# A convolution's two difference filters, each made of three filters over a quarter of the columns, and the order of the work around them

## The edit

Both difference filters are split once more in the same way. Filter `s` (0: even outputs, 9 taps; 1: odd outputs, 8 taps) works on the columns `hd[:, s]`. With those parted into even and odd ones, it becomes a filter of summed neighbouring taps (`tap4T`) over the odd ones, which serves both halves of its outputs, and two filters over second differences (`dd`, made by GpSimd in three more operations). That makes 26 matmuls of 4 x 32 columns in place of 17 of 4 x 64: 14 for the even outputs (5, 4 and 5), and 12 for the odd ones (4, 4 and 4), in the order of the list `FILTERS`. The second differences go into the four quarters of `bC`, the summed ones into half of `bA`, for which the first of them waits until ScalarE has copied `xnT` out of that bank. VectorE joins them in three operations in place of one. Apart from that, the order of the pieces is another on each engine, and the table `TAIL` is gone: the last quads run in the general order, with pieces left out whose quad doesn't exist.

```diff
@@ -42,6 +42,7 @@
 PAD = TAPS // 2
 PAIRS = TAPS // 2
 HALF = N // 2
+QUARTER = N // 4
 H1 = 4
 D1 = D // H1
 H2 = 8
@@ -62,288 +63,58 @@
 ORDERS = {
     "PE": [
-        ("l0_sum", 2, 8), ("l2_output", 5, 0), ("l2_weights", 5, 2, 0), ("l0_conv", 2, 12), ("l0_conv", 2, 13),
-        ("l0_conv", 2, 14), ("l2_weights", 5, 2, 1), ("l2_output_back", 5, 0), ("l0_conv", 2, 15), ("l0_conv", 2, 16),
...
+        ("l0_conv", 2, 16), ("l1_turn", 3, 1), ("l2_weights", 5, 0, 1), ("l0_sum", 2, 8), ("l1_output", 3, 1),
+        ("l2_weights", 5, 1, 0), ("l1_logits", 3, 2), ("l0_conv", 2, 17), ("l2_weights", 5, 1, 1),
+        ("l2_output", 5, 0), ("l2_weights", 5, 2, 0), ("l0_conv", 2, 18), ("l0_conv", 2, 19), ("l2_weights", 5, 2, 1),
+        ("l3_transposes", 6), ("l0_conv", 2, 20), ("l2_output_back", 5, 0), ("l0_conv", 2, 21), ("l0_conv", 2, 22),
+        ("l0_conv", 2, 23), ("l0_conv", 2, 24), ("l0_conv", 2, 25), ("l2_output_turn", 5, 0), ("l2_weights", 5, 3, 0),
...
     "DVE": [
-        ("l3_logits", 6), ("l2_norm", 5), ("l1_scores", 2), ("l2_project", 3), ("l0_messages", 1),
...
+        ("l1_scores", 2), ("l0_messages", 1), ("l2_norm", 5), ("l2_project", 3), ("l3_weights", 6),
...
+        ("l1_output_back", 2), ("l0_apply", 1), ("l2_output", 4, 3), ("l1_norm", 2), ("l3_logits", 5),
...
     "SP": [
-        ("l2_fetch", 5), ("l2_rows", 5), ("l2_parts", 4), ("l0_transposes", 1), ("l3_close", 8),
-    ],
-}
-TAIL = {
-    "PE": [
-        ("l2_output", -7, 0), ("l2_weights", -7, 2, 0), ("l0_sum", -4, 8), ("l0_conv", -4, 12),
-        ("l2_weights", -7, 2, 1), ("l2_output_back", -7, 0), ("l0_conv", -4, 13), ("l0_conv", -4, 14),
...
+        ("l3_close", 8), ("l2_fetch", 5), ("l2_rows", 5), ("l2_parts", 4), ("l0_transposes", 1),
     ],
 }
@@ -388,6 +159,8 @@
         maskraw = sb("maskraw", [GRAPHS, N])
         w2T = sb("w2T", [128, 20, 128])
         tap2T = sb("tap2T", [128, PAIRS, 128])
+        tap4T = sb("tap4T", [128, PAIRS // 2, 2, 128])
+        dd = sb("dd", [128, 2, 2, QUAD, HALF // 2 + PAD // 2])
         gateT = sb("gateT", [128, 9, 128])
         wseT = sb("wseT", [128, 128])
         nodeT = sb("nodeT", [128, GRAPHS])
@@ -508,7 +281,7 @@
         res = sb("res", [128, QUAD, 128])
 
         names = """w_in c_in col_in pool_c prep_ps prep_a prep_d late_in late_ps late_d
-            x0_in adj0_in x0T_ps adj0T_ps x0T_r adj0T_r mask_r h1_ps h1_r s_ps sa_r sb_r msg_ps msgb_r msg_r dist_ps ea_r hd_r sum_ps xs_r
+            x0_in adj0_in x0T_ps adj0T_ps x0T_r adj0T_r mask_r h1_ps h1_r s_ps sa_r sb_r msg_ps msgb_r msg_r dist_ps ea_r hd_r dd_r sum_ps xs_r xt_r
             aT_r xn_ps xn_r c2_ps xcb_r xc_r ghn_ps r_ps r_r r1_r t_r z_ps z_r gin_ps u_r n_r d_r sT_r e_r y0_r
             y0T_ps x1_r x1T_ps x1T_r ejs_r ej3_r ejT_ps ejT_r h1n_ps h1x_r z1_ps zl_r
             nm1_r p1_r p1T_ps p1T_r u1_ps u1s_r u1n_ps rc1_r o1_r y1_r
@@ -559,11 +332,15 @@
         LAST = QUADS + DEPTH - 1
 
         def run(engine, eng, pieces):
-            tail = [(name, QUADS + q, *more) for name, q, *more in TAIL[engine]]
-            middle = [(name, t - behind, *more) for t in range(LAST) for name, behind, *more in ORDERS[engine]
-                      if 0 <= t - behind < QUADS]
-            for name, q, *more in [piece for piece in middle if piece not in tail] + tail:
-                pieces[name](q, *more)
+
+            def step(t):
+                for name, behind, *more in ORDERS[engine]:
+                    q = t - behind
+                    if 0 <= q < QUADS:
+                        pieces[name](q, *more)
+
+            for t in range(LAST):
+                step(t)
 
 
         turn_qk = nc.dram_tensor("turn_qk", (2, 3, D2 * H2, QUAD * 128), BF16, kind="Internal").ap()
@@ -730,6 +507,14 @@
                 g_.tensor_tensor(hd[:, 0, :, :], h1[:, 0, :, :], h1[:, 1, :, :], ALU.subtract).then_inc(S["hd_r"], 1)
                 g_.tensor_tensor(hd[:, 1, :, 0:HALF + PAD - 1], h1[:, 0, :, 1:HALF + PAD], h1[:, 1, :, 0:HALF + PAD - 1],
                                  ALU.subtract).then_inc(S["hd_r"], 1)
+                gp.wait_ge(S["hd_r"], nth(q, 2, 2))
+                L = QUARTER + PAD // 2 - 1
+                halves = hd.rearrange("p s g (t f) -> p (s g) t f", f=2)
+                for f in range(2):
+                    g_.tensor_tensor(dd[:, f, :, :, 0:L].rearrange("p s g t -> p (s g) t"), halves[:, :, f:f + L, 0], halves[:, :, 0:L, 1],
+                                     ALU.subtract).then_inc(S["dd_r"], 1)
+                g_.tensor_tensor(dd[:, 0, 0, :, L:L + 1], halves[:, 0:QUAD, L:L + 1, 0], halves[:, 0:QUAD, L:L + 1, 1],
+                                 ALU.subtract).then_inc(S["dd_r"], 1)
 
             def l0_distances(q):
 
@@ -832,8 +617,10 @@
                     last = mm(bA[:, g, :], msg[:, g, :], aT[:, g, :], start=True, stop=True)
                 last.then_inc(S["xn_ps"], 1)
 
-            even, odd = (bC[:, :, :].rearrange("p g n -> p (g n)")[:, QUAD * HALF * i:QUAD * HALF * (i + 1)].rearrange("p (g n) -> p g n", g=QUAD)
-                         for i in range(2))
+            rest = bC[:, :, :].rearrange("p g n -> p (g n)").rearrange("p (f s g r) -> p f s g r", s=2, f=2, g=QUAD)
+            sums = bA[:, :, :].rearrange("p g n -> p (g n)")[:, 0:QUAD * HALF].rearrange("p (s g r) -> p s g r", s=2, g=QUAD)
+            FILTERS = [(s, kind, b) for kind in ("even", "odd", "sum") for s in range(2)
+                       for b in range(PAIRS // 2 + (s == 0 and kind != "odd"))]
             both = bB[:, :, :].rearrange("p g n -> p (g n)")[:, 0:QUAD * HALF].rearrange("p (g n) -> p g n", g=QUAD)
 
             def l0_sum(q, j):
@@ -851,12 +638,23 @@
                     pe.wait_ge(S["hd_r"], nth(q, 2, 2))
                     if later(q):
                         pe.wait_ge(S["x1_r"], nth(q, QUAD, 0))
-                if k <= PAIRS:
-                    last = mm(even, w2T[:, 2 * k, :], hd[:, 0, :, k:k + HALF], start=k == 0, stop=k == PAIRS)
+                s, kind, b = FILTERS[k]
+                last_b = PAIRS // 2 - 1 + (s == 0 and kind != "odd")
+                if k == 0:
+                    pe.wait_ge(S["dd_r"], nth(q, 3, 3))
+                if kind == "sum" and b == 0:
+                    pe.wait_ge(S["xn_r"], nth(q, 1, 1))
+                if kind == "sum":
+                    weights = tap4T[:, b, s, :] if b < PAIRS // 2 else w2T[:, TAPS - 1, :]
+                    moving = hd[:, s, :, :].rearrange("p g (t f) -> p g t f", f=2)[:, :, b:b + QUARTER, 1]
+                    dst = sums[:, s, :, :]
                 else:
-                    j = k - PAIRS - 1
-                    last = mm(odd, w2T[:, 2 * j + 1, :], hd[:, 1, :, j:j + HALF], start=j == 0, stop=j == PAIRS - 1)
-                if k == TAPS - 1:
+                    f = 1 if kind == "odd" else 0
+                    weights = w2T[:, 4 * b + 2 * f + s, :]
+                    moving = dd[:, f, s, :, b:b + QUARTER]
+                    dst = rest[:, f, s, :, :]
+                last = mm(dst, weights, moving, start=b == 0, stop=b == last_b)
+                if k == len(FILTERS) - 1:
                     last.then_inc(S["c2_ps"], 1)
 
             def l0_gate_hn(q):
@@ -1327,6 +1125,8 @@
             chain(v.tensor_scalar(sc[:, HBR:HBR + 2], tmp, 0.5, None, ALU.mult))
             assert n[0] == COLUMNS_D
             v.tensor_tensor(tap2T[:, :, :], w2T[:, 0:2 * PAIRS:2, :], w2T[:, 1:2 * PAIRS:2, :], ALU.add)
+            fours = w2T[:, 0:2 * PAIRS, :].rearrange("p (b f s) i -> p b f s i", f=2, s=2)
+            v.tensor_tensor(tap4T[:, :, :, :], fours[:, :, 0, :, :], fours[:, :, 1, :, :], ALU.add)
 
             dve.wait_ge(S["late_in"], 16 * 9)
             for i, dst in enumerate((wq, wk)):
@@ -1410,12 +1210,20 @@
                 v.scalar_tensor_tensor(xcb2, both.unsqueeze(3).to_broadcast([128, QUAD, HALF, 2]), sc[:, SC2:SC2 + 1],
                                        x0T[:, :, :].rearrange("p g (i s) -> p g i s", s=2), ALU.mult, ALU.add).then_inc(S["xs_r"], 1)
 
+            quarters = xcb[:, :, :].rearrange("p g n -> p (g n)").rearrange("p (r f s) -> p r f s", f=2, s=2)
+
             def l0_xc(q):
 
                 dve.wait_ge(S["xs_r"], nth(q, 1, 1))
                 dve.wait_ge(S["c2_ps"], nth(q, 1, 1))
-                v.scalar_tensor_tensor(xcb2, bC[:, :, :].rearrange("p g n -> p (g n)").rearrange("p (s g i) -> p g i s", s=2, g=QUAD),
-                                       sc[:, SC2:SC2 + 1], xcb2, ALU.mult, ALU.add).then_inc(S["xcb_r"], 1)
+                sums = bA[:, :, :].rearrange("p g n -> p (g n)")[:, 0:QUAD * HALF].rearrange("p (s r) -> p r s", s=2)
+                for f in range(2):
+                    v.scalar_tensor_tensor(quarters[:, :, f, :], sums, sc[:, SC2:SC2 + 1],
+                                           quarters[:, :, f, :], ALU.mult, ALU.add).then_inc(S["xt_r"], 1)
+                dve.wait_ge(S["xt_r"], nth(q, 2, 2))
```

(17 more changed lines are left out.)

## The computation

```python
xc = jnp.transpose(x, (0, 2, 1))
h = _bn(_conv1d(xc, conv1_w, 0), bn1_g, bn1_b, bn1_m, bn1_v)
h = jax.nn.relu(h)
h = _bn(_conv1d(h, conv2_w, 8), bn2_g, bn2_b, bn2_m, bn2_v)      # 17 taps, 128 x 128 weights each
x_conv = jnp.transpose(jax.nn.relu(h + xc), (0, 2, 1))
...
x_nmp = jnp.einsum('bnm,bmd->bnd', A, msg)
x_in = jnp.concatenate([x_conv, x_nmp], axis=-1)
gi = x_in @ w_ih.T + b_ih                                        # a GRU cell on x_in and x
...
return (1.0 - z) * nn_ + z * x
```

## Baseline

| | before |
|---|---|
| time, median of 3 (lowest to highest) | 1027.64 us (1027.6 to 1028.0) |
| time of the profiled execution | 1021.16 us |
| its span, first to last instruction | 1019.4 us |
| mean granted TensorE clock | 0.957 |
| TensorE busy | 879.8 us (86%), 6486 matmul records |
| VectorE busy | 609.6 us (60%) |
| ScalarE busy | 590.8 us (58%) |
| GpSimd busy | 252.6 us (25%) |

### One profiled run, no edit

How to read it: one execution, slowest core, us unless ns; L and a number is a source line. 1 busy time by engine, 2 the same in 40 slices (tenths; PEclk the granted TensorE clock), 3 DMA queues, 4 the chain that set the end, 5 groups by cost and what they waited for, 6 DMA issues and landing times.

```text
span 1019.4 us, 18581 instructions
## 1 busy us (share of the span) xinstructions
PE 879.8 (86%) x6486; PEld 611.5 (60%) x6486; DVE 609.6 (60%) x1903; ACT 590.8 (58%) x1625; POOL 252.6 (25%) x319
## 2 busy tenths in 40 slices
PE   3878879989999999999999999998989898775562
PEld 3655546666666767676757576766667575443442
DVE  3143354373848585767667675848575757755564
ACT  2245555657666666666757666666667565852131
POOL 5110413030414122141414140413221331421110
PEclk8999998999999999999999999999999999998775
DMA  4000040404040312223222203041130412123100
GB/s 123 21 22 1 13 112 3 108 18 105 22 98 30 99 40 75 63 66 73 66 73 65 71 32 98 14 127 42 44 94 4 104 44 69 49 73 85 43 12 21
DMA packets 47075, 59.11 MB, mean 58 GB/s; under 512 B 4961, under 2 KB 43062, under 8 KB 43222
## 3 DMA queue, kind: packets, MB, share of 16 engines
q1 hardware_dynamic: 46198, 57.26, 21.2%
q0 software_dynamic: 304, 0.66, 0.4%
q10 hardware_dynamic: 480, 0.01, 0.0%
HBM read 40.74 MB, written 17.17 MB: 57 GB/s over the span
## 4 chain that ended last, share of the span: by engine, by line
PE 63%; DVE 18%; DMA 5%; ACT 5%; issue 5%; POOL 3%; SPq 1%; DVEq 0%; POOLq 0%; ACTq 0%
PE bankC L855 6%; PE bankB L844 6%; PE bankC L858 5%; DMA qst<-turn_qk 5%; DVE x L1366 3%; DVE stats L1355 3%; PE bankD L756 2%; PE bankH L1011 2%; PE bankI L1064 2%; PE bankH L756 2%; PE bankB L825 2%; POOL rstd L704 2%; PE bankG L997 2%; PE bankD L921 1%; PE bankF L997 1%
## 5 line engine op out<-in xcount | busy, mean ns | idle before, releaser
L702 POOL TENSOR_SCALAR ve<-mv 128x4 f32<-128x4 f32 x64 | 15.0, 235 | 541.2 <-DVE mv L1360 541.2
L1187 ACT ACTIVATE p<-zl,nm 128x128 f32<-128x128 f32 x244 | 94.8, 394 | 21.2 <-DVE nm L1451 21.2
L1451 DVE TENSOR_REDUCE nm<-zl 128x4 f32<-128x512 f32 x61 | 41.8, 685 | 74.0 <-ACT zl L1177 73.7
L1177 ACT ACTIVATE zl<-bankD,h1e 128x128 f32<-128x128 f32 x244 | 69.9, 376 | 25.5 <-PE bankD L923 25.4
L844 PE MATMUL bankB<-h,tap2T 128*128 128x256 f32 x256 | 72.9, 395 | 0.8 <-ACT ea L1129 0.8
L855 PE MATMUL bankC<-wihraw,w2T 128*128 128x256 f32 x288 | 72.2, 384 | 0.0
L858 PE MATMUL bankC<-wihraw,w2T 128*128 128x256 f32 x256 | 68.1, 386 | 0.0
L704 POOL TENSOR_TENSOR rstd<-ve,half 128x4 f32<-128x4 f32 x64 | 66.7, 1042 | 5.3
L1473 DVE TENSOR_REDUCE nm<-bankF 128x4 f32<-128x512 f32 x64 | 44.1, 690 | 25.0 <-PE bankF L977 24.6
L855 PEld LDWEIGHTS bankC<-wihraw,w2T 128*128 128x128 f32 x288 | 52.5, 188 | 10.1 <-issue 2.8
L1194 ACT ACTIVATE p1T<-bankD 128x512 f32<-128x512 f32 x61 | 36.4, 596 | 32.4 <-PE bankD L756 31.4
(11 more groups left out here) (347 smaller groups left out, 2369.0 us busy)
## 6 DMA issues: line engine op xcount, KB each, us to landing
turn_qk<-pieces SPq DMA_DIRECT2D x32, 384.0 KB, 2.7
kst<-turn_qk SPq DMA_DIRECT2D x32, 384.0 KB
qst<-turn_qk SPq DMA_DIRECT2D x32, 384.0 KB
x<-in_x SPq DMA_DIRECT2D x16, 256.0 KB, 3.5
adj<-in_adj SPq DMA_DIRECT2D x16, 256.0 KB, 3.8
out<-res SPq DMA_DIRECT2D x16, 256.0 KB, 3.6
kst<-turn_qk SPq DMA_DIRECT2D x16, 128.0 KB
qst<-turn_qk SPq DMA_DIRECT2D x16, 128.0 KB
```

The costliest lines, as they stand in the source:

```text
L1177: last = a_(zls[lane(q, g)][:, h, :], bank1(q, g)[:, h, :], ACT.Prelu, bias=e1[:, g, h:h + 1], alpha=SLOPE)
L1187: last = a_(p1s[lane(q, g)][:, h, :], zls[lane(q, g)][:, h, :], ACT.Exp, bias=nm1[:, g, h:h + 1], accum_out=den1[:, g, h:h + 1])
L1451: v.tensor_reduce(nm1[:, g, :], zls[lane(q, g)][:, :, :], AX.X, ALU.max, negate=True).then_inc(S["nm1_r"], 1)
```

## Expected

TensorE was taken as the bound through the middle, dependencies in the last 69.4 us. 1027.6 - 22 (TensorE saving) + 1 (VectorE in the drain) + 7 (general order at the end) = 1013.6, say 1013 us; 8 in 10 between 999 and 1027.

## Measured

The kernel now needs 2.8% more time.

| | before | after |
|---|---|---|
| time, median | 1027.82 us | 1052.44 us |
| ratio, 95% interval | | 1.0279 (1.0233 to 1.0325) |
| time of the profiled execution | 1021.16 us | 1056.56 us |
| its span | 1019.4 us | 1054.8 us |
| TensorE busy | 879.8 us | 874.9 us |

The account below looks back on a forecast made before the run.

Parts of the forecast that it names:

- The saving on TensorE: Middle of the program: 26 matmuls of 0.222 us replace 17 of 0.434 us, 1.6 us per four graphs, counted as 22 us.
- the stride of two: In nine of the convolution's moving operands on TensorE, a stride of two was taken to cost nothing.
- the bound, so a saving is worth its length: In 400 to 650 us TensorE is busy 239.4 of 250 us; time taken from it is worth nearly its full length.
- The added work: Per round: three GpSimd differences, about 2 us, and two VectorE operations, about 0.8 us; both engines have room in the middle.
- The 1 us that was added for VectorE's joins in the drain: In the drain VectorE's additions sit in a chain and cost 1 us.
- The table of the last steps: Last steps in the general order: some pieces of the last graphs stand behind unrelated ones, 7 us lost; least certain term.
- The way to slower that the prediction named: Last graphs' attention queues in five draining steps, 5 to 6 us each, 28 us: 1034 us; slower at all 0.13.
- the rest: In the slower case, what the new order's waits take back besides the 28 us of the draining steps, giving 1034 us.

## Looking back

### Why the prediction was wrong

**The main cause.** The new order of the pieces made the steady rounds longer. (A round is the time from one quad to the next, here its steady length in 300 to 650 us.) With the old convolution and the new order the kernel took 1065.65 us and a round 57.5 us; with the old convolution and the old order, both without the table of the last steps, 1033.42 us and 54.2 us: 32.2 us for the order alone. With the new convolution it is 1052.44 against 1022.23 us, 30.2 us, and 56.7 against 53.4 us a round. Both ways the order costs 3.3 us a round. The prediction priced the order only in the last steps and had no term for it in the middle; that is the step that failed.

**How the order costs it.** It puts VectorE's two products of `l3_weights`, which read two tensors in SBUF each, to the moment when GpSimd runs `aT` and `x2c`. They stretch from 0.69 us to 1.55 and 1.65 us, the row maxima behind them come late, and TensorE waits 1.2 us a round for them. Two small operations on `den` are stretched as well: over the whole kernel their means grow from 208 to 504 ns and from 184 to 452 ns. TensorE waits up to 1.5 us a round for `y`, which follows them, and did not wait for it in the old order. Putting `l3_weights` alone back to its old place gave 1039.62 us, 12.8 us less than the changed kernel, and the round fell from 56.7 to 55.1 us. Leaving every list as changed and cutting GpSimd's `aT` to a few columns, which leaves out part of the adjacency product, freed one of the two products (0.69 us again): 1046.24 us. There the two products together took 0.8 us less, and so did the round (55.9 us). So the stall of the products is shown to be a cost by itself; that of `den` was not taken away by itself, and its share stays open.

The Trainium skill, "SBUF — State Buffer", section "SBUF: two separate sides", says of this that GpSimd and VectorE share a pair of ports under an exclusive lock, held for a whole instruction, and that a VectorE instruction takes it with two SBUF inputs (against a GpSimd operation that reads SBUF) or in a two-port mode. The traces agree: the row maxima, which read PSUM, take 0.68 to 0.69 us beside a busy GpSimd as well as beside an idle one, a maximum over one SBUF input (`zl`) takes 0.67 us beside GpSimd's `h3x`, and GpSimd's own `x2c` stretches from 1.27 to 1.72 us behind VectorE's product. `den<-den`, with a single SBUF input of two columns, took 1.14 us beside GpSimd's `pieces`; by that rule it would have to run in a two-port mode, which no run here shows.

**The rest of the order's cost.** A round with `l3_weights` put back still takes 1.7 us more than the 53.4 us of the new convolution in the old order. TensorE waits there up to 1.3 us for the copy `u2s`, 0.6 us for `y` and 0.6 us for `w2raw` a round; in the old order its steady longest are 0.9 us for `o` and 0.7 us for `x1T`. Moving the copies of `l0_s` behind `u2s` made it 1048.12 us, as the wait went on to `o` (1.6 us). What order would give the best round was not settled.

**The saving on TensorE was right in size of work, but little more than half of it in time.** The prediction counted 26 matmuls of 0.222 us for 17 of 0.434 us, 1.6 us a quad, and 22 us of time. The new records take 0.111 us each; the ones with the stride of two, taken as free, 0.119 us, which is 0.14 us a round. TensorE's busy time in the whole kernel fell from 889.0 to 867.4 us (both in the old order without the table), 21.6 us or 1.35 us a round. The time fell by 11.2 us, from 1033.42 to 1022.23 us, and a steady round by 0.8 us, in the new order too (57.5 to 56.7). TensorE's busy share of the middle went from 96% to 95%: it spent part of the gain waiting. For what, the waits show only in part (two for a DMA, 1.4 us in ten rounds); that VectorE with about 1 us and GpSimd with 1.5 us more work a round hold it up is likely, but not shown. Taking 96% of busy as "the bound, so a saving is worth its length" was too simple.

**The added work was sized about right and is no main cause.** Forecast were 2 us a quad on GpSimd and 0.8 us on VectorE. Measured: two differences of 0.67 us and one of 0.20 us on GpSimd, 1.5 us, and two joins of 0.48 us on VectorE. With all of it and the old order the kernel stands at 0.998 of the one before (0.9951 to 1.0009), in spite of the lost table. The 1 us that was added for VectorE's joins in the drain did not show: from the last `l0_mix` to the end it is 192.5 us with them and 195.2 us without.

**The table of the last steps was right in size.** Forecast were 7 us; taking only the table away cost 9.3 us, ratio 1.0081 (1.0049 to 1.0114). The way to slower that the prediction named, 5 to 6 us in each of the five draining steps, 28 us, did not come: the whole loss without the table is those 9.3 us. It added that the waits of the new order take back "the rest", but its 1034 us had no term for them, and they are what made the kernel slower.

### What to carry to other kernels

A change of order is a change of its own: price it in the steady rounds too, by laying each moved piece of VectorE beside what GpSimd does at that time. In this kernel operations with two inputs in SBUF belong where GpSimd is idle, and those that read PSUM can stand where it is busy. When work is taken from an engine that is busy for 96% of the time but takes part in a long exchange with others, the time can follow by little more than half, as here; count on no more until a run shows it. And compare rounds of the same kind: a table for the last steps can reach into rounds that look steady.

### What the runs showed of the hardware

A VectorE operation on two columns, 0.17 us long, took 1.14 us beside a running GpSimd operation: it started at 511.79 us and ended at 512.93, where GpSimd's `pieces`, begun at 511.74 us, ended at 512.90. The stall goes by what is left of the other engine's instruction, not by the size of one's own. And a float32 matmul of 128 columns took about half of one of 256 (records of 0.111 and 0.217 us) even with new weights for each, so that cutting the moving side down to 128 columns lost next to nothing.
